# Moving angles and router logits into the third attention's tail, and dividing after the products with values

## The edit

- The position tensor is loaded at the start of the third attention instead of behind the barrier, and the angles are computed on VectorE near the end of the attention, ahead of `centre(NB - 1)`.
- The last four sequences' logits are split: three are done in the same place (with one GpSimd power), one stays behind the barrier. GpSimd does its power there ahead of three memsets.
- TensorE and VectorE wait behind the barrier for one load (the mask) or none. The `rep` tile is made behind the choice of places.
- The exponentials are transposed undivided. A matrix `same_head` of ones within a head lets TensorE sum them, already spread over a head's eight features, in two pairs of matmuls ahead of each half of the products with values. VectorE takes reciprocals of the sums and multiplies the product by them; this takes the place of ScalarE's copy to `attnT`.
- ScalarE copies each half's transposes right behind that half's exponent.

```diff
 layer2_attention, sync:
                 load_fold(1)
+                sp.dma_start(K.pos_i[:, :], A["posT"]).then_inc(K.pos_loaded, 16)
 layer2_attention, vector:
+                def angles():
+                    v.wait_ge(K.pos_loaded, 16)
+                    ...
+                    nc.vector.tensor_copy(K.pos[:, :], K.pos_i[:, :]).then_inc(angle_chain, 1)
+                    ...     # ten further operations on 128x16, each waiting for the one before
+                def late_moments():
+                    v.wait_ge(parts_done, NB - 1)
+                    for k in range(NB - G4, NB - 1):
+                        m = nc.vector.bn_aggr(K.moments[:, k, :], K.st6[:, k, :])
+                    ...
+                    nc.vector.tensor_scalar(K.var[:, own], K.moments[:, own, 1], EPS_LN, None, ALU.add).then_inc(router_var, 1)
+                def late_logits():
+                    v.wait_ge(router_rstd, TURNS4)
+                    for k in range(NB - G4, NB - 1):
+                        nc.vector.tensor_scalar(K.ctx[:, k, 0:D], K.x[:, k, :], ..., ALU.subtract, ALU.mult)
+                    ...
+                    nc.vector.tensor_tensor(product[:, 1, 0:G4 - 1, :], K.ctx[:, own, 0:D], bc(K.w["router2"]...), ALU.mult)
+                    ...
+                    nc.vector.tensor_reduce(K.logits[:, own], product[:, 1, 0:G4 - 1, :], AX.X, ALU.add)
                 router_logits(TURNS4 - 2)
                 finish(NB - 2)
+                late_moments()
+                angles()
+                late_logits()
                 centre(NB - 1)
                 finish(NB - 1)
 layer2_attention, gpsimd:
                 out_rstd(NB - 2)
+                pool.wait_ge(router_var, TURNS4)
+                nc.gpsimd.tensor_tensor(K.rstd[:, own], K.var[:, own], K.neg_half[:, own], ALU.pow).then_inc(router_rstd, 1)
                 out_rstd(NB - 1)
 last_layers:
-    LAST = NB - G4
+    LAST = NB - 1
 last_layers, sync and tensor:
-                sp.dma_start(pos_i[:, :], A["posT"]).then_inc(loaded, 16)
-                sp.wait_ge(loaded, 32)
+                sp.wait_ge(loaded, 16)
-                pe.wait_ge(loaded, 32)
+                pe.wait_ge(loaded, 16)
                 for g in range(NG):
                     if g % 2 == 0:
-                        pe.wait_ge(event["probabilities"], g // 2 + 1)
+                        pe.wait_ge(event["exp"], g // 2 + 1)
                 ...
                     if b % 16 == 0:
-                        pe.wait_ge(event["probT"], b // 16 + 1)
+                        n = b // 16
+                        pe.wait_ge(event["probT"], n + 1)
+                        for half in range(2):
+                            m = nc.tensor.matmul(K.S[64 * half:64 * half + 64, n, 0:2 * P], same_head[:, :, :], probT[:, 2 * n:2 * n + 2, half, :],
+                                                 start=True, stop=True)
+                        m.then_inc(event["heads_summed"], 1)
 last_layers, vector:
-                v.wait_ge(loaded, 32)
-                ...     # the angles
-                tell("repeated")
                 v.wait_ge(event["router_turned"], 1)
                 ...
                 tell("places")
+                link(nc.vector.tensor_copy(rep[...], ...))
+                tell("repeated")
+                link(nc.vector.tensor_copy(same_head[:, :, :], bc(K.w["head16b"][:, :].unsqueeze(2), [P, HH, HD])))
                 ...
                 for half in range(2):
-                    v.wait_ge(event["exp"], half + 1)
-                    link(nc.vector.tensor_reduce(total[:, own, :], prob[:, own, :, :], AX.X, ALU.add))
-                    link(nc.vector.reciprocal(total[:, own, :], total[:, own, :]))
-                    link(nc.vector.tensor_tensor(prob[:, own, :, :], prob[:, own, :, :], bc(total[:, own, :]...), ALU.mult))
-                    tell("probabilities")
+                    v.wait_ge(event["heads_summed"], half + 1)
+                    nc.vector.reciprocal(recT[:, 2 * P * half:2 * P * half + 2 * P], K.S[:, half, 0:2 * P]).then_inc(event["divided"], 1)
+                v.wait_ge(event["divided"], 2)
+                v.wait_ge(event["attended"], 1)
+                nc.vector.tensor_tensor(attnT[:, :], K.J[:, 0, :], recT[:, :], ALU.mult).then_inc(event["attnT"], 1)
 last_layers, scalar:
-                act.wait_ge(event["angles"], 1)
                 nc.scalar.activation(cs[:, :, 4:8], ang[:, :, :], ACT.Sin).then_inc(event["sines"], 1)
                 ...
                     nc.scalar.activation(prob[:, own, :, :], prob[:, own, :, :], ACT.Exp).then_inc(event["exp"], 1)
-                for half in range(2):
-                    own = slice(2 * half, 2 * half + 2)
                     act.wait_ge(event["prob_turned"], half + 1)
                     nc.scalar.copy(probT[...], K.T[:, half, :]).then_inc(event["probT"], 1)
                 keep_rows(16, 24)
-                act.wait_ge(event["attended"], 1)
-                nc.scalar.copy(attnT[:, :], K.J[:, 0, :]).then_inc(event["attnT"], 1)
 last_layers, gpsimd:
+                pool.wait_ge(event["variances"], 1)
+                nc.gpsimd.tensor_tensor(K.rstd[:, own], ..., ALU.pow).then_inc(event["rstd"], 1)
                 nc.gpsimd.memset(sel2...), memset(qT2...), memset(pad...)
-                pool.wait_ge(event["variances"], 1)
-                nc.gpsimd.tensor_tensor(K.rstd[:, own], ..., ALU.pow).then_inc(event["rstd"], 1)
```

More of the change, by code:

```diff
@@ L1847, in _ @@
                 statistics(T - 1)
+ROUND = 1.5 * 2.0 ** 23
+TWO_PI = (6.28125, 0.0019350051879882812, 3.0199159795074593e-07)
 def layer2_attention(nc, K, A):
@@ L1927, in layer2_attention @@
         router_sum = sem("router_sum")
+        late_rows = sem("late_rows")
+        late_product = sem("late_product")
+        angle_chain = sem("angle_chain")
         with nc.Block() as block:
@@ L2206, in _ @@
                         v.wait_ge(folded_back, 2)
+                def angles():
+                    v.wait_ge(K.pos_loaded, 16)
+                    v.wait_ge(K.w_loaded[5], K.w_count[5])
+                    ang, turns = K.ang[:, :, :], K.turns[:, :, :]
+                    nc.vector.tensor_copy(K.pos[:, :], K.pos_i[:, :]).then_inc(angle_chain, 1)
+                    v.wait_ge(angle_chain, 1)
+                    nc.vector.tensor_tensor(ang, bc(K.pos[:, :].unsqueeze(2), [P, 4, 4]),
+                                            bc(K.w["inv_freq"][:, :].unsqueeze(1), [P, 4, 4]), ALU.mult).then_inc(angle_chain, 1)
+                    v.wait_ge(angle_chain, 2)
+                    nc.vector.tensor_scalar(turns, ang, 0.15915494309189535, ROUND, ALU.mult, ALU.add).then_inc(angle_chain, 1)
+                    v.wait_ge(angle_chain, 3)
+                    nc.vector.tensor_scalar(turns, turns, -ROUND, None, ALU.add).then_inc(angle_chain, 1)
+                    v.wait_ge(angle_chain, 4)
+                    for i, part_of_2pi in enumerate(TWO_PI):
+                        nc.vector.scalar_tensor_tensor(out=ang, in0=turns, scalar=-part_of_2pi, in1=ang, op0=ALU.mult, op1=ALU.add)\
+                            .then_inc(angle_chain, 1)
+                        v.wait_ge(angle_chain, 5 + i)
+                    nc.vector.tensor_scalar(ang, ang, 3.1415925, -3.1415925, ALU.min, ALU.max).then_inc(angle_chain, 1)
+                    v.wait_ge(angle_chain, 8)
+                    nc.vector.tensor_scalar(turns, ang, -1.0, None, ALU.mult).then_inc(angle_chain, 1)
+                    v.wait_ge(angle_chain, 9)
+                    nc.vector.tensor_tensor(turns, turns, ang, ALU.max).then_inc(angle_chain, 1)
+                    v.wait_ge(angle_chain, 10)
+                    nc.vector.tensor_scalar(turns, turns, -1.0, 1.5707963267948966, ALU.mult, ALU.add)
@@ new lines, in late_moments @@
+                def late_moments():
+                    v.wait_ge(parts_done, NB - 1)
+                    for k in range(NB - G4, NB - 1):
+                        m = nc.vector.bn_aggr(K.moments[:, k, :], K.st6[:, k, :])
+                    m.then_inc(moments_done, 1)
+                    v.wait_ge(moments_done, TURNS4)
+                    own = slice(NB - G4, NB - 1)
+                    nc.vector.tensor_scalar(K.var[:, own], K.moments[:, own, 1], EPS_LN, None, ALU.add).then_inc(router_var, 1)
@@ new lines, in late_logits @@
+                def late_logits():
+                    own = slice(NB - G4, NB - 1)
+                    v.wait_ge(router_rstd, TURNS4)
+                    for k in range(NB - G4, NB - 1):
+                        nc.vector.tensor_scalar(K.ctx[:, k, 0:D], K.x[:, k, :], K.moments[:, k, 0:1], K.rstd[:, k:k + 1],
+                                                ALU.subtract, ALU.mult).then_inc(late_rows, 1)
+                    v.wait_ge(late_rows, G4 - 1)
+                    nc.vector.tensor_tensor(product[:, 1, 0:G4 - 1, :], K.ctx[:, own, 0:D],
+                                            bc(K.w["router2"][:, :].unsqueeze(1), [P, G4 - 1, D]), ALU.mult).then_inc(late_product, 1)
```

(45 more changed lines are left out.)

## The program it belongs to

```python
x = x + tanh(g_xattn[2]) * L2_xattn(layernorm(x), ctx, ...)
x = x + tanh(g_ffn[2])   * L2_ffn(layernorm(x), mask, position_ids, ...)

def L2_ffn(x, attention_mask, position_ids, router_w, router_b, wq, wk, wv, wo, w1, w2, ln1, ln2):
    weights = (x @ router_w)[..., 0] + router_b[0]
    topv, topi = top_k(weights, k)
    sel_idx = sort(topi[:, :k - 1])
    x_sel, pos_sel, w_sel = x[bidx, sel_idx], position_ids[bidx, sel_idx], weights[bidx, sel_idx]
    hn = rmsnorm(x_sel, ln1)
    q, kk, v = rope(heads(hn @ wq), pos_sel), rope(heads(hn @ wk), pos_sel), heads(hn @ wv)
    sc = einsum('bhqd,bhkd->bhqk', q, kk) / sqrt(hd) + m_sel[:, None]
    a = softmax(sc, axis=-1)
    o = einsum('bhqk,bhkd->bhqd', a, v).transpose(0, 2, 1, 3).reshape(b, k - 1, d) @ wo
    x1 = x_sel + o
    x2 = x1 + gelu(rmsnorm(x1, ln2) @ w1) @ w2
    return zeros_like(x).at[bidx, sel_idx].set(x2 * w_sel[..., None]) + x * (1 - sel_mask)[..., None]
```

## Where the time went without the edit

| what | value |
|---|---|
| time, median of 3 runs | 1422.09 us (1420.0 to 1422.72) |
| profiled execution: its time, its span | 1423.95 us, 1422.1 us |
| busy share of the span | PE 93%, PEld 70%, DVE 76%, ACT 49%, POOL 46% |
| granted clock 1068.0 to 1084.6 us | 0.50 |
| granted clock 1092 to 1115 us | 1.00 |
| granted clock 1115 to 1117, 1117 to 1136 us | 0.70, 0.50 |
| granted clock 1150 to 1170 us | 0.50 |
| output projection, four products of 128 columns, 128 wide (L2647) | 2.08 us, from 1127.36 us |
| one VectorE operation on 128x16 of the angles (L2825) | 0.17 us, the next one 0.21 us after its start |

### Its profile

One profiled execution on the slowest core, in us unless ns is written; L12 is line 12 of the kernel. 1 busy time (PEld: TensorE's weight loads), 2 busy tenths in 40 slices (PEclk: granted clock), 3 DMA queues, 4 the chain that ended last, 5 costly groups with the idle time before them and its releaser, 6 DMA issues. The chain is left out here.

```text
span 1422.1 us, 28838 instructions
## 1 busy us (share of the span) xinstructions
PE 1329.3 (93%) x11035; PEld 996.0 (70%) x11043; DVE 1076.6 (76%) x2381; ACT 694.9 (49%) x1094; POOL 650.0 (46%) x838
## 2 busy tenths in 40 slices
PE   6999979999899889999999999999975689999998
PEld 4677747777666578888888878888864545666666
DVE  5888756877788658888888888887655669888832
ACT  3666634445433134444444444444432537888843
POOL 3555527443355514444444444444341046878631
PEclk9999979999999999999999999999997669999999
DMA  7252114231222300000000011110000000000001
GB/s 222 86 169 72 49 59 131 111 120 61 62 62 69 83 22 23 24 23 24 23 24 24 23 38 38 47 33 9 1 1 8 3 11 13 12 14 13 7 23 37
DMA packets 57498, 66.51 MB, mean 47 GB/s; under 512 B 8538, under 2 KB 44228, under 8 KB 56980
## 3 DMA queue, kind: packets, MB, share of 16 engines
q1 hardware_dynamic: 56096, 64.15, 15.0%
q10 hardware_dynamic: 1268, 0.53, 0.2%
HBM read 62.09 MB, written 2.49 MB: 45 GB/s over the span
## 5 line engine op out<-in xcount | busy, mean ns | idle before, releaser
L2288 POOL TENSOR_TENSOR l_exp<-l_exp,l_rec 128x1024 f32<-128x1024 f32 x64 | 121.4, 1897 | 315.4 <-DVE l_rec L2107 315.4
L1967 PE MATMUL J<-ctxT,w_wkv 128*128 128x128 f32 x1024 | 126.3, 283 | 2.7 <-DVE l_gbias L2083 2.7
L1967 PEld LDWEIGHTS J<-ctxT,w_wkv 128*128 128x128 f32 x1024 | 120.2, 196 | 6.7 <-issue 3.0
L1980 PE MATMUL J<-w_wkv,ctxT 128*128 128x512 f32 x256 | 120.7, 594 | 0.0
L2105 DVE TENSOR_REDUCE l_rec<-l_exp 128x8 f32<-128x1032 f32 x64 | 78.6, 1228 | 47.6 <-ACT l_exp L2235 47.6
L2091 DVE TENSOR_REDUCE l_top<-S 128x8 f32<-128x1024 f32 x64 | 78.0, 1219 | 27.8 <-PE S L2007 27.3
L2230 ACT COPY l_qT<-J 128x512 f32<-128x512 f32 x64 | 37.5, 586 | 114.2 <-PE J L1995 114.2
L2221 ACT ACTIVATE l_kT<-J,l_neg_nullk 128x512 f32<-128x512 f32 x64 | 43.5, 680 | 88.1 <-PE J L1967 88.0
L3171 ACT ACTIVATE l_exp<-l_exp 128x1024 f32<-128x1024 f32 x64 | 67.7, 1058 | 38.1 <-DVE l_exp L3036 38.1
L2027 PEld LDWEIGHTS O<-l_expT,l_vals 128*64 128x64 f32 x1024 | 54.9, 137 | 33.5 <-ACT l_expT L2239 29.8
L2235 ACT ACTIVATE l_exp<-l_exp 128x1032 f32<-128x1032 f32 x64 | 68.2, 1065 | 20.4 <-DVE l_exp L2097 19.1
(11 more groups left out here) (483 smaller groups left out, 3488.9 us busy)
## 6 DMA issues: line engine op xcount, KB each, us to landing
m_spread<-m_kept SPq DMA_DIRECT2D x32, 512.0 KB, 5.5
ctxT<-in_ctxT SPq DMA_DIRECT2D x64, 128.0 KB, 3.7
m_spread<-m_kept SPq DMA_DIRECT2D x32, 256.0 KB, 4.8
l_fold_w<-in_up_w SPq DMA_DIRECT2D x9, 512.0 KB, 4.0
l_fold_w<-in_down_w SPq DMA_DIRECT2D x9, 512.0 KB, 3.8
ctx<-in_ctx SPq DMA_DIRECT2D x8, 512.0 KB, 5.1
w_wkv<-in_L_xattn_Wkv SPq DMA_DIRECT2D x1, 2048.0 KB, 8.2
l_kT<-in_ctxT SPq DMA_DIRECT2D x64, 32.0 KB
```

The source lines that it names most:

```text
L1967: m = nc.tensor.matmul(K.J[:, i, t * P:(t + 1) * P], K.w["wkv2"][:, j, f:f + P], ctxT[:, b % 4, j, :], start=(j == 0), stop=(j == 1))
L1980: m = nc.tensor.matmul(K.J[:, 0, :], ctxT[:, b % 4, j, :], K.w["wkv2"][:, j, f:f + 512], start=(j == 0), stop=(j == 1))
L2288: nc.gpsimd.tensor_tensor(exp[:, s, :, 0:P], exp[:, s, :, 0:P], bc(rec[:, s, :].unsqueeze(2), [P, NT, P]), ALU.mult)\
```

## Timing with the edit

Faster: a run takes 0.66% less time than it did.

| | before | changed |
|---|---|---|
| time, median of 10 runs | 1421.89 us (1418.49 to 1425.12) | 1411.32 us (1410.22 to 1417.69) |
| profiled execution: time, span | 1423.95, 1422.1 us | 1411.98, 1410.2 us |

The ratio is 0.9934, with a 95% interval of 0.992 to 0.9948: about 9.4 us less, 7.4 to 11.4 by the interval (the two medians are 10.6 us apart).

The account below looks back on a forecast made before the run. A chain in which each engine waits for another was taken to bound the time; 6.1 (barrier) - 0.2 (moved work) + 1.3 (softmax) = 7.2 us, with a small clock share: 1414.5 us, between 1409.5 and 1417.5.

Parts of the forecast that it names:

- The barrier: Behind the third attention's barrier: turned logits read near 1071.5 instead of 1077.62, mask landing near 1071.0; 6.1 us off the chain.
- The moved work: Angles (2.3 us) and logits work (2.5 us) just fit VectorE's 4.99 us idle in the attention; 0.2 us charged.
- The softmax: Third feed-forward's softmax: second transposes 3.5 us earlier, two pairs of sums 1.0 us each, multiplication 0.1 us; net 1.3 us.
- The clock: TensorE's clock in the softmax stage falls to 0.50 as before; if full, some 4 us more; small share counted.
- The rival: No gain, 1422 us: slow stretch of 1150 to 1170 us costs 5 us, last sequence delayed 2 us; within 0.2%: 0.05.

Follow-up runs that it names:

- first part alone: The change with its softmax part undone (only angles, three sequences' logits and the single load wait), against the kernel before: 1419.16 us, ratio 0.997.

## Afterwards

### Why the prediction was right, and where its steps missed

The main cause of the measured outcome is that the chain behind the third attention's barrier and in the third feed-forward's softmax has less work on it: 6.9 us in the profiles (5.08 at the barrier, 1.79 in the softmax), of 9.4 us measured (ratio 0.9934, 0.992 to 0.9948), or 7.7 us in a second measurement of the same kernel (0.9946, 0.9928 to 0.9964). With the part at the barrier alone the kernel took 4.3 us less, with the softmax part alone 3.8. What goes beyond the 6.9 us lies in stages whose instructions didn't change, where TensorE's clock differed.

The forecast was 7.2 us and a small share for the clock. That it came so close is in part luck: the barrier gave 1.0 us less than forecast, the start of the fourth attention 2.5 us more, for which the sum had only its small share for the clock.

**The barrier.** The prediction said that the turned logits would be read 6.1 us earlier, with the mask's load as the next limit. The direction held and the size was 5.08 us, from 13.00 to 7.92 us behind the last statistics, the 7.92 us the same in four traces: two of the changed kernel, one of its first part alone, one with ten useless products added. With the first part of the change alone the kernel took 1419.16 us, ratio 0.997 (0.9948 to 0.9992). The missing 1.0 us is a term that the sum lacked: GpSimd now clears its tiles just when VectorE normalises the last rows, and that operation took 1.88 us, ending 0.1 us behind the second memset. So the logits were ready behind the mask and not ahead of it. With the memsets held back until the logits were in, it took 0.35 us, the turn waited for the mask instead, and the stage took 6.80 us, 6.2 less than before: the predicted figure. The Trainium skill, "SBUF — State Buffer", section "Who interferes with whom", says that a `tensor_scalar` of VectorE in the mode that uses two ports and an instruction of GpSimd shut each other out of a shared pair of ports, whoever is first. The trace agrees that one waits for the other, 1.88 beside 0.35 us, but VectorE started 0.81 us ahead of the second memset and waited for that one too. That the memsets are the cause is shown by holding them back; that it goes by the ports is the skill's account. GpSimd's order was part of the diff; the prediction has no term for it.

**The moved work.** The prediction charged 0.2 us for the angles and logits moved into the attention, since VectorE idled 4.99 us ahead of the last statistics. After the change 0.30 us of idle time are left there, and the last two statistics are 7.95 us apart as before, so it cost nothing. It is a tight fit.

**The softmax.** Forecast were 3.5 us from earlier transposes, minus 2.1 us for the sums and the multiplication, with the clock falling as before; that makes 1.4, where the prediction wrote 1.3. Measured, with the clock falling to half: 3.58 us from the transposes, minus 0.9 us for each pair of sums (1108.08 to 1108.99, where 1.0 was forecast), minus 0.2 us for the multiplication (TensorE waits 0.87 us ahead of the projection instead of 0.69). Another 0.2 us came in, half of it between the transposes and the first products, and the net is 1.79. The reciprocals of 1.76 us stayed hidden behind the products, as said.

**The clock, the step that failed in size.** The prediction gave a full clock in the softmax stage "some 4 us more" and then put only a small share of it in the sum. With the softmax part alone on the kernel before, the stage ran at 1.00 and took 6.92 us instead of 13.01, and the kernel took 1418.07 us, ratio 0.9973 (0.9957 to 0.9988), about 3.8 us less and not 1.3. TensorE idles 1.6 us ahead of each of the two sets of transposes, where it idled 5.3 and 1.1 us. In three traces with the whole change, one of them with the memsets held back, the clock still fell there (0.54 to 0.56, 10.9 to 11.3 us). With ten useless products in the two gaps it stayed full and the stage took 6.92 us. So the full clock in this stage is worth 4.3 us (6.92 beside 11.22). What keeps it full is not shown: the ten products are one trace against three, and with the softmax part alone it stayed full too, with the same two gaps and nothing in them. Of the 4.3 us the whole time kept only 0.9 (1412.97 beside 1413.87); in the trace with the ten products the fourth attention began 2.5 us slower.

The Trainium skill, "TensorE: Matmul & The Clock Gate", section "What's actually happening", says that the clock has two levels, set by how busy TensorE has been, and that the moment of a change varies from run to run. The traces agree: the same instructions of the fourth attention's start took 22.65 us at 0.55 in the kernel before and 20.18 us at 0.65 after, and the stage from the turned logits to the scores took 29.3 us in one execution of the changed kernel and 32.3 in another. Most of the runs' times follow their mean clock (one of 1417.69 us at 0.970 doesn't). Of the 20 runs of the changed kernel, 13 have a mean clock of 0.971 or more, and of 39 runs of the kernel before, timed beside the later measurements, 3. At 0.972 the changed kernel took 1410.2 to 1413.8 us and the one before 1415.7 to 1415.8; at 0.966 and less they took 1415.8 to 1418.1 and 1420.8 to 1425.8. So at one and the same mean clock the kernels are closer than 9.4 us (4.7 us between the medians at 0.972), and part of the gain is that the changed kernel reaches the higher mean clock more often.

**What is not settled.** That the changed kernel has the higher mean clock more often is measured; why is not. That the start of the fourth attention gains its 2.5 us by the change itself is not shown either. It was 20.2 to 20.3 us in the three traces with the whole change and 19.4 us with the softmax part alone, so it goes with that part, but 22.64 us with ten useless products added to the whole change, which has that part too. With the first part alone it was 22.64 us, and 22.65 in the one trace of the kernel before. The 2.24 us that the profiled execution had gained ahead of the changed code don't belong to the change: in a second profiled execution of the same kernel the third attention took 569.84 us up to there, beside 569.87 before and 566.18 in the first.

**The rival.** For no gain the prediction asked for 5 us lost to a longer half clock at the start of the fourth attention and 2 us of delay of the last sequence in the third. That start was not longer in any trace (22.64 us at most, 22.65 before), and the delay did not come. Losses to the clock did occur elsewhere, of up to 2.4 us in one stage (32.30 us from the turned logits to the scores, instead of 29.88).

### What to carry to other kernels

In a stretch where every engine waits for another, the trace of the one kernel gives the gain stage by stage: check the sum by cutting both spans at the same events, and count only the stages whose instructions changed. When work is reordered on GpSimd, look at what VectorE does in that very microsecond. And where TensorE's idle time shrinks from one long gap to two short ones, ask what its clock will do behind it: here a full clock shortened the stage by more (4.3 us) than the removed work did (1.8 us), where it came, though the whole time kept 0.9 us of it.

### What the runs showed of the hardware that was not expected

- A VectorE `tensor_scalar` of 128x128 that met two memsets of GpSimd, one right behind the other (0.95 us each), took 1.88 us and got through only behind the second; alone it took 0.35 us. In the kernel before, one of 128x4 that met the first of the two memsets took 0.52 us instead of 0.17 and ended with that one (1068.96).
- TensorE's products with 16 columns and a new weight load each ran in 3.55 us for 64 at a clock of 0.50 and in 1.99 us at 1.00, and the clock stayed at 1.00 through all 128 of them in two traces, and in the five others it had fallen before they began.
- A VectorE reciprocal of 128x256, from PSUM, took 1.76 us and one of 128x32 took 0.35 us: about 6.3 ns for each further element of a row (1.41 us over 224).
